# First attention, last head: its steps are set between the quarters of the output pair ahead

**Profile.** The page is one execution under the profiler, slowest core; times in us unless marked ns, Lnnn a source line. Parts: engine busy times, 40 slices in busy tenths (PEclk is TensorE's granted clock), DMA queues, the critical chain, the costliest instruction groups (busy, mean ns, idle before and its releaser), DMA issues. The chain is left out here.

```text
span 1898.2 us, 27558 instructions
## 1 busy us (share of the span) xinstructions
PE 1832.8 (97%) x10157; PEld 1438.7 (76%) x10157; DVE 1127.3 (59%) x1889; ACT 481.2 (25%) x653; POOL 997.1 (53%) x1164
## 2 busy tenths in 40 slices
PE   7999999999999999999999889998989999999999
PEld 5888888888888888888888768887754444467887
DVE  6674774774864856747747563313676788626601
ACT  4221211221211211212112020002314667653200
POOL 6676755755855747657537345534731222245432
PEclk9999999999999999999999989999996999999999
DMA  3111111111111101111101112211043333011112
GB/s 102 48 56 54 45 42 47 39 50 39 44 50 36 60 25 47 50 45 40 37 25 51 63 46 83 79 35 50 24 70 54 55 56 58 16 34 51 51 45 73
DMA packets 50502, 93.58 MB, mean 49 GB/s; under 512 B 8752, under 2 KB 13488, under 8 KB 50032
## 3 DMA queue, kind: packets, MB, share of 16 engines
q1 hardware_dynamic: 49776, 91.13, 17.6%
q10 hardware_dynamic: 640, 1.31, 0.5%
HBM read 76.15 MB, written 2.10 MB: 41 GB/s over the span
## 5 line engine op out<-in xcount | busy, mean ns | idle before, releaser
L385 POOL TENSOR_TENSOR a_w_l<-a_raw,a_w_h 128x1024 fp32r<-128x1024 f32 x96 | 204.8, 2133 | 8.0
L737 DVE TENSOR_TENSOR x<-x,a_ps 128x1024 f32<-128x1024 f32 x64 | 78.0, 1219 | 167.8 <-PE a_ps L184 167.8
L1698 ACT ACTIVATE a_pr<-a_ps 128x1024 f32<-128x1024 f32 (+1 forms) x192 | 153.5, 813 | 79.3 <-PE a_ps L1918 59.6
L1634 POOL TENSOR_SCALAR_AFFINE_SELECT a_pr<-a_pr 128x256 f32<-128x256 f32 x128 | 52.2, 408 | 199.9 <-ACT a_pr L1698 199.2
L72 POOL TENSOR_TENSOR tick<-neg_half 128x1 f32<-128x1 f32 x120 | 35.1, 293 | 214.9 <-PE a_ps L184 207.8
L184 PE MATMUL a_ps<-a_tt_h,a_w_l 128*128 128x512 f32 x376 | 147.6, 392 | 0.0
L183 PE MATMUL a_ps<-a_tt_l,a_w_h 128*128 128x512 f32 x376 | 147.2, 391 | 0.0
L182 PE MATMUL a_ps<-a_tt_h,a_w_h 128*128 128x512 f32 x376 | 147.1, 391 | 0.0
L1938 PE MATMUL a_ps<-a_K,a_Q 64*128 64x512 f32 (+2 forms) x384 | 131.6, 441 | 7.2 <-DVE a_mx L1826 2.3
L182 PE MATMUL a_ps<-xh_h,a_w_h 128*128 128x512 f32 x290 | 120.2, 414 | 4.0 <-POOL a_w_l L385 3.3
L182 PE MATMUL f_ps<-xh_h,f_w_h 128*128 128x512 f32 x304 | 119.5, 393 | 2.6 <-PEq L2072 2.6
(11 more groups left out here) (251 smaller groups left out, 4744.5 us busy)
## 6 DMA issues: line engine op xcount, KB each, us to landing
a_raw<-in_a_wpair SPq DMA_DIRECT2D x96, 256.0 KB, 2.7
f_raw<-in_f_w SPq DMA_DIRECT2D x33, 320.0 KB, 2.9
a_raw_s<-in_a_wout SPq DMA_DIRECT2D x32, 256.0 KB, 3.0
f_raw<-in_f_w SPq DMA_DIRECT2D x32, 256.0 KB, 2.6
a_raw_s<-in_a_wv SPq DMA_DIRECT2D x28, 256.0 KB, 2.6
a_cst<-in_a_cst SPq DMA_DIRECT2D x32, 129.0 KB, 2.3
a_Q<-a_q_h SPq DMA_DIRECT2D x64, 64.0 KB
a_K<-a_k_h SPq DMA_DIRECT2D x54, 64.0 KB
```

Of the source, the lines that this page charges most:

```text
L385: nc.gpsimd.tensor_tensor(to_l, src, to_h, ALU.subtract).then_inc(done, 1)
L737: nc.vector.tensor_tensor(a, a, units[i], ALU.add).then_inc(s("out_added"), 1)
L1634: nc.gpsimd.affine_select(tri, tri, [[0, 2], [1, P]], ALU.is_ge, 0.0, base=0, channel_multiplier=-1).then_inc(s("selected"), 1)
L1698: nc.scalar.activation(pr[n % SLOTS][:, 2 * i:2 * i + 2, 0:width], S[at % 2][:, :, skip:skip + width], ACT.Exp, scale=0.25).then_inc(s("sc ...
```

**Timings so far.**

| | us |
|---|---|
| median of 3 runs (1894.72 to 1906.45) | 1895.48 |
| the profiled execution's own time | 1899.93 |
| its span | 1898.2 |
| TensorE busy in the span | 1832.8 (97%) |
| VectorE, GpSimd, ScalarE busy | 1127.3, 997.1, 481.2 |

**Computes.**

```
q, k, v = silu(h @ qkv_w.T)                       # 32 heads, dim 128
out_n = (q k^T * decay) v + (q * q_decay) kv      # block by block, kv carried on
attn = attn * rsqrt(mean(attn^2 over all 4096) + eps) * norm_w
x = x + (sigmoid(h @ gate_w.T) * attn) @ out_w.T  # then the next block: layernorm(x)
```

**Modification.** The last head gets steps of its own on TensorE and VectorE. The quarters of the output pair ahead (heads 28 and 29 of 0 to 31) stand between its parts; the last pair's quarters follow, with the sum of squares and the layer norm's transposes set among them. The last gate is taken in halves by VectorE and ScalarE, the high parts of the last two heads are made by ScalarE, and the last pair's split tiles lie in space of their own (over tiles that are free by then, the output weights in the space of w_h and w_l; GpSimd splits them there behind the wait for p4). x is loaded again tile by tile, with a semaphore each. The diff, cut to its core:

```diff
+        late = ExitStack()
+        with late:
+            def over(name, shape, dt=F32R):
+                return late.enter_context(nc.sbuf_tensor(f"a0_{name}", shape, dt))
+            g30 = [over("g30_h", [P, T]), over("g30_l", [P, T])]
+            over("under_more", [P, WP + T - 2 * T], F32)
+            g31 = [over("g31_h", [P, T]), over("g31_l", [P, T])]
         raw = sb("raw", [P, WP])
+        th = [sb("th0", [P, T])]
+        qT, kT = sb("qT", [P, T]), sb("kT", [P, T])
         raw_s = sb("raw_s", [P, 2, D])
...
+        qdT = sb("qdT", [P, T])
         k_nat = sb("k_nat", [P, NC, P])
...
+        LAST_G = [[tile[:, :] for tile in tiles] for tiles in (g30, g31)]
+        LAST_O = [[w_h[:, i * D:(i + 1) * D], w_l[:, i * D:(i + 1) * D]] for i in range(2)]
+        LAST_UNITS = [TU, UNIT[0], TU, UNIT[0]]
...
             sp.wait_ge(s("attn_done"), H0)
-            sp.dma_start(x_again[:, :, :], x_dram.rearrange("(t p) d -> p t d", p=P)).then_inc(s("x_again_in"), 16)
+            for t in range(NT):
+                sp.dma_start(x_again[:, t, :], x_dram[t * P:(t + 1) * P, :]).then_inc(s(f"x_again_in{t}"), 16)
...
+                pool.wait_ge(s(f"raw_s_in{i}"), 16 * (4 * NG - 2 + i))
+                pool.wait_ge(s("p4"), 6 * NG - 1)
+                both(*LAST_O[i], raw_s[:, i, :], s("o_ready"), s("o_hi"), H0 - 2 + i)
...
+            pool.wait_ge(s("last_squared"), 2)
             pool.wait_ge(s("sq_added"), H0 - 1)
             nc.gpsimd.tensor_tensor(sq_sum[:, :], sq_sum[:, :], sq, ALU.add).then_inc(s("sq_added"), 1)
...
-            square(H0)
+            act.wait_ge(s("gated"), H0 - 1)
+            nc.scalar.activation(LAST_G[0][0], TH[2][:, :], ACT.Identity, scale=nw_half[:, H0 - 2:H0 - 1]
+                                 ).then_inc(s("g_hi"), 1)
+            for half in (1, 0):
+                act.wait_ge(s("attn_done"), H0)
+                if half == 0:
+                    act.wait_ge(s("last_gated"), 1)
+                nc.scalar.activation(halves(sq)[half], halves(SC)[half], ACT.Square).then_inc(s("last_squared"), 1)
+            for half in range(2):
+                act.wait_ge(s("last_gated"), half + 1)
+                nc.scalar.activation(halves(LAST_G[1][0])[half], halves(TH[3])[half], ACT.Identity,
+                                     scale=nw_half[:, H0 - 1:H0]).then_inc(s("last_g_hi"), 1)
...
+
+            def keys(n, j):
+
+                dve.wait_ge(s("keys_turned"), n + 1)
+                nc.vector.tensor_scalar(k_nat[:, :, :].rearrange("p c d -> p (c d)"), TU,
+                                        cst[:, j % 2, 2 * P:2 * P + 1], None, ALU.mult
+                                        ).then_inc(s("k_nat_ready"), 1)
...
+            def last_step():
+
+                g, j, n = NG - 1, G4 - 1, H0 - 1
+                p = qk_pair(g, j, True)
+                sums(p, U1_QK, n - 1)
+                states(n, j - 1)
+                more_sums(p, n, kT[:, X2])
+                last_sums(p, n, U1_QK, qT[:, X1], qT[:, X2], kT[:, X1])
+                gate(n, j - 1, 2 * NG)
+                keys(n, j)
+                add_square(n)
+                decay(n, g, j)
+                decay_scores(n, j)
+                states(H0, j)
+                add_out(2 * g, 0)
+                dve.wait_ge(s("g_hi"), n)
+                nc.vector.scalar_tensor_tensor(out=LAST_G[0][1], in0=TH[2][:, :], scalar=nw_half[:, n - 1:n],
+                                               in1=LAST_G[0][0], op0=ALU.mult, op1=ALU.subtract
+                                               ).then_inc(s("g_ready"), 1)
+                add_out(2 * g, 1)
+                dve.wait_ge(s("th_ready"), 2 * NG + 1)
+                dve.wait_ge(s("attn_done"), H0)
+                for half in range(2):
+                    if half:
+                        dve.wait_ge(s("last_squared"), 1)
+                    to = halves(TH[3])[half]
+                    nc.vector.scalar_tensor_tensor(out=to, in0=to, scalar=1.0, in1=halves(SC)[half], op0=ALU.add,
+                                                   op1=ALU.mult).then_inc(s("last_gated"), 1)
+                for half in range(2):
+                    dve.wait_ge(s("last_g_hi"), half + 1)
+                    nc.vector.scalar_tensor_tensor(out=halves(LAST_G[1][1])[half], in0=halves(TH[3])[half],
+                                                   scalar=nw_half[:, H0 - 1:H0], in1=halves(LAST_G[1][0])[half],
+                                                   op0=ALU.mult, op1=ALU.subtract).then_inc(s("last_g_ready"), 1)
...
+            for j in range(G4 - 1):
                 step(NG - 1, j, False, True)
-            states(H0, G4 - 1)
-            gate(H0, G4 - 1, 2 * NG + 1)
-            gate_high(H0, G4 - 1, None)
-            gate_low(H0, G4 - 1)
+            last_step()
+
+            def add_last(i):
+
+                dve.wait_ge(s("last_done"), i + 1)
+                if i == 3:
+                    dve.wait_ge(s("out_added"), 8 * NG - 4)
+                a = acc[:, 2 * i:2 * i + 2, :].rearrange("p a b -> p (a b)")
+                nc.vector.tensor_tensor(a, a, LAST_UNITS[i], ALU.add).then_inc(s("last_added"), 1)
+
+            add_last(0)
             dve.wait_ge(s("sq_summed"), 1)
             nc.vector.tensor_scalar(ms[:, :], SC[:, 0:NT], 1.0 / (H0 * DH0), EPS, ALU.mult, ALU.add
                                     ).then_inc(s("ms_ready"), 1)
+            add_out(2 * NG - 2, 3)
 
             def x_out(t):
                 if t % 2 == 0:
...
+            def output_part(pair, i, free):
+                for wait in (free[0:1], free[1:], [(s("out_added"), 4 * pair + 1)],
+                             [(s("out_added"), 4 * pair + 2)])[i]:
+                    pe.wait_ge(*wait)
+                for c in range(2):
+                    t = slice((2 * i + c) * P, (2 * i + c + 1) * P)
+                    out = UNIT[i % 2][:, c * BANK:(c + 1) * BANK]
+                    for h in range(2):
+                        last = mm3(nc, out, g_h[:, h, t], g_l[:, h, t], o_h[:, h, :], o_l[:, h, :], h == 0, h == 1)
+                last.then_inc(s("out_done"), 1)
...
-            def score(n, start):
+            def turn_keys(n, start):
                 pe.wait_ge(s("k_ready"), n + 1)
                 if not start:
                     pe.wait_ge(s("state_done"), n)
@@ -918,6 +999,8 @@
                     q = slice(c * P, (c + 1) * P)
                     last = nc.tensor.transpose(TU[:, q], kT[:, q], ident[:, :])
                 last.then_inc(s("keys_turned"), 1)
+
+            def score(n, start):
                 if not start:
                     pe.wait_ge(s("gated"), n)
...
+            def last_out(i):
+
+                for c in range(2):
+                    t = 2 * i + c
+                    q = slice(t * P, (t + 1) * P)
+                    out = LAST_UNITS[i][:, c * BANK:(c + 1) * BANK]
+                    for h in range(2):
+                        last = mm3(nc, out, LAST_G[h][0][:, q], LAST_G[h][1][:, q], *LAST_O[h], h == 0, h == 1)
+                last.then_inc(s("last_done"), 1)
+
+            def last_step():
+                g, j, n = NG - 1, G4 - 1, H0 - 1
+                p = qk_pair(g, j, True)
+                free = after_pair(p + 1)
+                first_products(p, [(s("plain_half"), 2), (s("th_ready"), 2 * NG + 1), (s("c21"), p)], p + 2)
+                update(n, j - 1)
+                last_products(p, p + 2)
+                attend(n, j - 1)
+                turn_keys(n, False)
+                pe.wait_ge(s("g_ready"), H0 - 2)
+                pe.wait_ge(s("o_ready"), H0 - 2)
+                output_part(2 * g, 0, free)
+                score(n, False)
+                update(H0, j)
+                output_part(2 * g, 1, free)
+                attend(H0, j)
+                output_part(2 * g, 2, free)
+                pe.wait_ge(s("g_ready"), H0 - 1)
+                pe.wait_ge(s("last_g_ready"), 1)
+                pe.wait_ge(s("o_ready"), H0)
+                last_out(0)
+                pe.wait_ge(s("sq_added"), H0)
+                pe.wait_ge(s("last_gated"), 2)
+                for t in range(NT):
+                    last = nc.tensor.matmul(SC[:, t:t + 1], sq_sum[:, t * P:(t + 1) * P], ones[:, :],
+                                            start=True, stop=True)
+                last.then_inc(s("sq_summed"), 1)
+                output_part(2 * g, 3, free)
+                pe.wait_ge(s("out_added"), 8 * NG - 5)
+                last_out(1)
+                pe.wait_ge(s("last_g_ready"), 2)
+                pe.wait_ge(s("last_added"), 1)
+                last_out(2)
+                ln_tensor(nc, pe, s2, b2, F0_EARLY, F0_EARLY[0:2])
+                pe.wait_ge(s("last_added"), 2)
+                last_out(3)
+                pe.wait_ge(s("out_added"), 8 * NG - 4)
+                ln_tensor(nc, pe, s2, b2, F0_EARLY, F0_EARLY[2:])
 
...
-            def last_out(t, h):
-
-                q = slice(t * P, (t + 1) * P)
```

(74 more changed lines are left out.)

**Estimate beforehand.** The prediction took a chain alternating between TensorE and VectorE to bound the kernel around the change. Its terms, 2.8 + 2.1 + 2.2 + 1.5 - 0.7, gave about 8 us off: 1887.5 us, range 1883.5 to 1892.

**Effect.** The kernel needs nearly the same time, 0.32% less.

The kernel after took 1893.63 us (median of 20 runs, 1887.9 to 1898.53), the kernel before 1896.13 us in its 20 runs (1894.57 to 1906.45). The ratio of the undisturbed runs is 0.9968, with a 95% interval of 0.9956 to 0.9980: 0.32% faster, or 0.0032 x 1895.48 = 6.1 us (3.8 to 8.3). The plain medians lie only 2.5 us apart, the means 5.0 us: 13 of the runs of before lie between 1894.57 and 1897.93 us and seven between 1902.17 and 1906.45, so its median falls into the lower group. The profiled execution of after took 1893.43 us.

The account below looks back on a forecast made before the run.

Parts of the forecast that it names:

- a forecast of about 8 us: Path that sets the end, before the next stage's common barrier: 2.8 + 2.1 + 2.2 + 1.5 - 0.7 us gained.
- The waits of 2.83 us before the update and 2.13 us before the sum of squares go: Last head of the first attention: interleaved quarters give each TensorE wait matmuls to cover it, removing 2.83 and 2.13 us.
- A new gap of about 0.7 us before the last pair's first quarter: Before the last output pair: the halved gate must pass ScalarE and VectorE, adding about 0.7 us (estimate).
- No other new wait: the sum has none: Last head and output pairs: the forecast sum subtracts only the 0.7 us gap before the last pair's first quarter.
- 2.2 us from TensorE's level: Last pair: about 12 matmuls spanning 4.96 us would take 2.8 us without the fall to the lower level; some 2.2 us return.
- 1 to 2 us from the shared gate, the early weights and the products behind the sum of squares: Last gate shared by three engines, weights split earlier, products behind the sum of squares: another 1 to 2 us gained (estimate).
- The layer norm behind stays limited by VectorE, and the next stage starts slowly as before: Behind the output pairs: VectorE still limits the layer norm; TensorE still waits about 5.5 us for the slowly starting next stage.
- The strongest other way, TensorE kept at its lower level through all 96 matmuls: Both output pairs: shorter pieces with waits lose 96 x 0.19 us, 18 us, giving 1906 us; slower by over 1%: 0.02.
- the last term: The 1.5 us in the sum for the shared last gate, earlier weights and products behind the sum of squares.

**Why the prediction was right in its direction and too high in its sum.**

The main cause: the quarters of the output pair ahead now fill TensorE's waits in the last head, so that fewer matmuls of the last pair stand ahead of the value that the next stage waits for. With the four quarters together again, and all else of the change kept, the stretch from head 30's attention to the feed-forward took 56.73 us, against 47.28 us after the change and 54.87 us before; the interleaving is worth 9.45 us there against bare waits, and without it nothing of the gain is left. (Before the change the waits ahead of the last attention and behind it were not bare: 18 matmuls of head 30, the first of the last pair, stood there.) In the change as a whole that stretch became 7.59 us shorter, against a forecast of about 8 us, and the kernel 6.1 us (interval 3.8 to 8.3).

Point by point:

- *The waits of 2.83 us before the update and 2.13 us before the sum of squares go.* Right: neither carries a wait after the change.
- *A new gap of about 0.7 us before the last pair's first quarter.* Mis-sized: it is 1.79 us. The first half of the last gate's low part took 2.35 us because GpSimd added its squares at the same time; with that add held back it took 0.75 us and the gap was 0.19 us.
- *No other new wait: the sum has none.* This was missed: the last attention now waits 0.89 us for the seven carried states. VectorE needs 2.6 us for them, which a quarter of 2.8 us would cover, but began them only at 1064.78, about 1 us after the update. Shortly ahead of them its product of queries and decay took 2.29 us while GpSimd split weights of the feed-forward; in the kernel before, where GpSimd did that later, it took 1.22 us. That this is the cause is read from the rows and was not tested by a run. In the waits the balance is 2.83 + 2.13 - 1.79 - 0.89 = 2.3 us, not 4.3.
- *2.2 us from TensorE's level.* About right, by another count: of the twelve slow matmuls only the six ahead of the first scaled tile (the first tile that VectorE scales once the sum of squares is known) were on the path (6 x 0.20 = 1.2 us), but the sum of squares fell as well, from 2.66 to 1.84 us. Together 2.0 us.
- *1 to 2 us from the shared gate, the early weights and the products behind the sum of squares.* Mis-sized and lumped. Before, 24 matmuls of the last pair stood ahead of the first scaled tile, now 12: 12 x 0.23 = 2.8 us. With the sum of squares set behind two more quarters the first scaled tile came 5.1 us later, some 3.5 of them by order alone, so this term is real. The halved gate alone brought nothing in the kernel before (56.63 us against 54.87).
- *The layer norm behind stays limited by VectorE, and the next stage starts slowly as before.* Right: 16.16 and 16.15 us from the first scaled tile to the feed-forward, and 16.14 to 16.15 us in four of the five experiments' kernels (16.83 us with the sum of squares late).
- 2.3 + 2.0 + 2.8 is 7.1 of the 7.58 us up to the first scaled tile; the rest was not traced to single rows. That the forecast sum of 8 comes so close is in part luck: the waits gave 2.0 us less than forecast, the last term 1.3 us more.
- *The strongest other way, TensorE kept at its lower level through all 96 matmuls.* It did not come, but parts of it did, where a wait was longer and once where nothing up to it was different: with the gate whole again a quarter took 5.25 us instead of 2.81, and this, with the longer wait, took back half of the gain.

What the prediction left out is the rest of the kernel. 1.28 us were gained ahead of the change and 2.37 us lost behind it in the profiled pair, mainly by the granted clock at places that the change does not touch. Ahead of it, TensorE fell behind a wait of 3.26 us for GpSimd's split weights before the change (granted clock 0.68 from 1041.6 to 1047) and kept its level behind one of 2.89 us after it (1.00). Behind it, about 1.6 of the 2.37 us were lost behind one wait of 2.2 us in the feed-forward, where TensorE kept its level before the change and fell after it. That the change plays no part in this is argued from the identical instructions, not shown. Such places moved the part behind the stretch between 784.8 and 794.3 us in seven traces, and the 20 runs of after between 1887.9 us (mean clock 0.984) and 1898.53 us (0.977). So the median of the 20 runs, 1893.63 us, lies above the range of 1883.5 to 1892, while the median of before times the ratio, 1889.4 us, lies in it. For a gain of 0.3% the range should have carried this scatter.

Left open: how much of the halved gate's worth is its own. Whole again it cost 3.8 us, of which 0.9 us are a longer wait; the rest is a fall of level behind a wait of 2.71 us, and behind the unchanged wait of 1.79 us TensorE fell in one kernel (sum of squares late) and not in another (the change itself), though their instructions are the same up to there. For the same reason the 2.0 us from the level, read from one trace of each kernel, need not come back in every run.

**What to carry to other kernels.**

At the end of a loop over heads, where two engines answer each other, set finished work of the step ahead between the parts of the chain rather than in front of it; count the gain as the waits that vanish less the ones that appear, and then ask which matmuls still stand ahead of the value that the next chain waits for. Where VectorE is on that path and reads two operands from SBUF, hold a GpSimd add that is not urgent until it is done. A gain below half a per cent is best read in the trace, from one mark to another around the change, for the rest of a TensorE-bound kernel can move by more than that (here by 9.5 us over seven traces).

**What the runs showed of the hardware that was not expected.**

The same wait does not have the same price. Behind 2.8 us before the update TensorE kept its upper level in the kernel before (update 1.83 us) and fell with the halved gate alone (2.53 us); behind 1.79 us it kept it after the change and fell with the sum of squares late (granted clock 0.66). In both pairs the instructions up to the wait are the same. Behind 2.18 us in the feed-forward three traces kept it and four fell. The two levels show as starts 0.23 and 0.43 us apart, 2.4 and 1.2 GHz. The Trainium skill (TensorE: Matmul & The Clock Gate, Part 1) says of a kernel's start that the count of matmuls at the lower level varies from run to run of the same kernel; the seven traces, of seven kernels with the same instructions at that place of the feed-forward, show the like far behind the start: none in three, about eight in four.

GpSimd's add of 1024 columns took 2.37 us with VectorE's low part beside it and 2.40 us without, while the first half of that low part, 512 columns, went from 0.75 to 2.35 us: the engine that began second paid all of it.
